# Reordering the opening of a two-layer mixture-of-experts kernel: shorter warming block, first dense product earlier, rows split from PSUM, activation tables loaded elsewhere

## The edit

The last warming block has 26 matmuls and not 62. The two transposes of the first chains stand each one place further forward, between the pooled product and an exponential. The first two router logits move from ahead of unit 0 to behind it, and the chains of sequences 2 to 7, with all that hangs on them by position (the bisection that finds the gate threshold, the gates), move by 0.9 units; so unit 0 stands directly behind the last exponential. `xsplit` reads the transposed rows from PSUM and not from the copy in SBUF (it still waits for the copy), and the bank is free once the split is done. Two one-element activations ask for the gelu tables, one behind the last exponential and one ahead of the first tile unit of layer 1.

```diff
-    "chains": -0.6,
+    "chains": 0.3,
...
-WARM = [52, 14, 10, 62]
+WARM = [52, 14, 10, 26]
...
-        PT = [-34.5, -33.5]
+        PT = [-35.2, -34.2]
...
-            misc.append((PB[b] + PD[1] if b > 1 else PT[b], ("pt", b), (p_ev, b + 1)))
-            misc.append((PB[b] + PD[4] if b > 1 else -32.0 + 0.5 * b, ("pl", b), (p_lc, b + 1)))
+            misc.append((PB[b] + PD[1] if b > 1 else PT[b], ("pt", b), (p_x, b + 1)))
+            misc.append((PB[b] + PD[4] if b > 1 else 0.4 + 0.05 * b, ("pl", b), (p_lc, b + 1)))
...
+        def gelu_table(act):
+
+            act.activation(junk[0:1, 0, 2:3], onesb[0:1, 0:1], ACT.Gelu)
+
+        at("act", US - 0.25, gelu_table)
...
-                link(dve, "dve", dve.tensor_scalar(o_h, pT[:, b % 2, :], XP, None, ALU.mult))
-                dve.scalar_tensor_tensor(o_l, pT[:, b % 2, :], XP, o_h, ALU.mult, ALU.subtract).then_inc(p_x, 1)
+                src = bank[mb[("pt", b)][0]][:, 0:256]
+                link(dve, "dve", dve.tensor_scalar(o_h, src, XP, None, ALU.mult))
+                dve.scalar_tensor_tensor(o_l, src, XP, o_h, ALU.mult, ALU.subtract).then_inc(p_x, 1)
...
                 if i == B - 1:
                     act.wait_ge(ld["g0"], 32)
+                    act.activation(junk[0:1, 0, 1:2], onesb[0:1, 0:1], ACT.Gelu_apprx_tanh)
```

## What the kernel has to compute

```python
def _L0_cond_ref(hidden, W1, b1, v, prompt_type_ids):
    attn_in = jnp.tanh(jnp.einsum('bsd,da->bsa', hidden, W1) + b1)
    scores = jnp.einsum('bsa,a->bs', attn_in, v)
    ...
    masked_scores = jnp.where(mask, scores[:, None, :], NEG_INF)
    p = jax.nn.softmax(masked_scores, axis=-1)
    cnt = jnp.sum(mask, axis=-1).astype(hidden.dtype)
    return jnp.einsum('bjl,bld->bjd', p, hidden) / cnt[..., None]

def _L0_ffn_ref(x, gate_weight, w1, b1, w2, b2):
    logits = jnp.einsum('bld,ed->ble', x, gate_weight)
    kth_val = jnp.sort(logits.reshape(-1))[B * L * CAPACITY - 1]
    gates = logits * (logits >= kth_val)
    h = jax.nn.gelu(jnp.einsum('bld,ehd->bleh', x, w1) + b1, approximate=True)
    y = jnp.einsum('bleh,edh->blde', h, w2) + b2.T[None, None]
    return jnp.einsum('blde,ble->bld', y, gates)

x = x + _L0_ffn_ref(_L0_cond_ref(x, ...), ...)
x = x + _L1_ffn_ref(_L1_cond_ref(x, ...), ...)   # exact gelu, top 2 of 8 experts
```

## Where the time went without the edit

| | |
|---|---|
| median of 3 runs | 358.28 us (357.68 to 358.92) |
| the profiled execution's own time | 359.5 us |
| span of that execution in the profile | 357.0 us |
| TensorE matmul busy (PE) | 341.8 us, 96% |
| VectorE busy (DVE) | 245.8 us, 69% |
| ScalarE busy (ACT) | 236.8 us, 66% |
| GpSimd busy (POOL) | 166.9 us, 47% |
| PE clock granted, 40 equal slices, tenths | 9998799999999999999999999999999999999999 |

### Its profile

How to read it: one execution, slowest core, us unless ns; L and a number is a source line. 1 busy time by engine, 2 the same in 40 slices (tenths; PEclk the granted TensorE clock), 3 DMA queues, 4 the chain that set the end, 5 groups by cost and what they waited for, 6 DMA issues and landing times. The chain is left out here.

```text
span 357.0 us, 7184 instructions
## 1 busy us (share of the span) xinstructions
PE 341.8 (96%) x2142; PEld 200.7 (56%) x2142; DVE 245.8 (69%) x728; ACT 236.8 (66%) x422; POOL 166.9 (47%) x167
## 2 busy tenths in 40 slices
PE   8997999999999999999989989989998999989994
PEld 6766664444444444545544535446897999534441
DVE  0356475777773768797978767547699897348774
ACT  2465357777777776578767756738686888666661
POOL 5499997300000775533884864740033410177720
PEclk9998799999999999999999999999999999999999
DMA  7659932530005664434454310121234422753321
GB/s 214 207 108 412 399 121 72 158 87 0 0 2 150 150 163 130 121 89 94 117 155 133 87 47 9 53 67 56 76 105 119 121 63 61 145 145 81 83 51 59
DMA packets 47231, 40.27 MB, mean 113 GB/s; under 512 B 7010, under 2 KB 41426, under 8 KB 47066
## 3 DMA queue, kind: packets, MB, share of 16 engines
q1 hardware_dynamic: 44600, 35.99, 35.5%
q0 software_dynamic: 1568, 3.18, 3.2%
q10 hardware_dynamic: 1026, 0.65, 0.6%
HBM read 28.14 MB, written 11.67 MB: 112 GB/s over the span
## 5 line engine op out<-in xcount | busy, mean ns | idle before, releaser
L725 DVE SCALAR_TENSOR_TENSOR l<-bank,h 128x512 f16<-128x512 f32 x118 | 80.2, 683 | 21.2 <-ACT h L713 19.0
L701 ACT ACTIVATE bank<-bank,b1f 128x512 f32<-128x512 f32 x80 | 52.9, 661 | 56.1 <-PE bank L618 56.0
L667 PE MATMUL bank<-h,w 128*128 128x512 f32 x160 | 82.6, 598 | 0.0
L788 POOL TENSOR_TENSOR acc<-acc,tmp 128x512 f32<-128x512 f32 x32 | 42.3, 1322 | 73.3 <-DVE tmp L766 61.4
L713 ACT ACTIVATE h<-bank 128x512 f16<-128x512 f32 x108 | 64.3, 595 | 3.7 <-PE bank L657 1.2
L701 ACT ACTIVATE h<-bank,b1f 128x512 f32<-128x512 f32 x80 | 55.0, 687 | 10.2 <-PE bank L618 9.4
L616 PE MATMUL bank<-xh,whl 128*128 128x512 f16 x128 | 48.8, 381 | 0.8 <-DVE l L725 0.6
L618 PE MATMUL bank<-xh,whl 128*128 128x512 f16 x128 | 48.7, 381 | 0.0
L617 PE MATMUL bank<-xl,whl 128*128 128x512 f16 x128 | 48.7, 381 | 0.0
L1887 POOL DMA_INDIRECT whl<-sorted_out,idx x24 | 23.3, 969 | 31.3 <-DMA sorted_out<-yo 24.3
L694 ACT ACTIVATE bank<-bank,b1f 128x256 f32<-128x256 f32 x76 | 30.6, 444 | 10.4 <-PE bank L595 8.4
(11 more groups left out here) (218 smaller groups left out, 660.2 us busy)
## 6 DMA issues: line engine op xcount, KB each, us to landing
Gs<-gates SPq DMA_DIRECT2D x40, 256.0 KB, 5.0
wraw<-in_w SPq DMA_DIRECT2D x16, 512.0 KB, 3.9
sorted_in<-zer SPq DMA_DIRECT2D x14, 448.0 KB, 6.7
wraw<-sorted_in SPq DMA_DIRECT2D x19, 128.0 KB, 2.2
sorted_out<-yo SPq DMA_DIRECT2D x19, 128.0 KB, 2.3
first<-in_xtm SPq DMA_DIRECT2D x1, 1024.0 KB, 8.8
mg<-in_gbc SPq DMA_DIRECT2D x8, 128.0 KB
w<-in_w SPq DMA_DIRECT2D x8, 128.0 KB, 2.3
```

The costliest lines, as they stand in the source:

```text
L667: pe.matmul(o[:, :], w2[:, e, j * 128:j * 128 + 128], h32[:, nfull[u] % NH, :], start=(c == 0), stop=(c == 3))\
L701: act.activation(o, bank[u % 4][:, :], ACT.Gelu if layer else ACT.Gelu_apprx_tanh, bias=b1f[layer][:, e * 4 + c:e * 4 + c + 1], scale=1.0 ...
L725: dve.scalar_tensor_tensor(l16[:, slot(u), :], bank[u % 4][:, :], HS, h16[:, slot(u), :], ALU.mult, ALU.subtract).then_inc(s_lo, 1)
L788: eng.tensor_tensor(a, a, tmp[:, i % NTMP, :], ALU.add).then_inc(s_acc, 1)
```

## A guess before measuring

TensorE, busy 96% of the span, was taken as the bound. 358.3 - 5.4 (router-logit wait and clock loss behind it) + 0.6 (new wait) = 353.5 us; predicted 353.6 us, range 351.3 to 357.6.

## On the chip

Faster: a run takes 0.7% less time than it did.

The changed kernel took 355.82 us (median of 7 runs, 355.21 to 356.69), against 358.28 us (356.88 to 360.67, 7 runs): a ratio of 0.993, with a 95% interval of 0.9905 to 0.9955. It is faster, by 2.5 us where 4.7 had been forecast (353.6 us).

A forecast was written before the change was run, and what follows sets the result against it.

The forecast's parts named there:

- the clock term: Behind the third router logit's wait, clock at 0.50 (34 to 38) and 0.71 (38 to 42): 2.0 plus 1.2 us regained.
- The wait itself: At 33.41 a router logit keeps TensorE waiting 2.16 us for a normalisation; the new order gives VectorE time, removing it.
- one new wait: The second router logit waits in its bank for sequence 2's normalisation, longest part 0.61 us; 0.6 us charged.
- The shorter warming block: Opening: 36 of 62 matmuls cut, some 2.1 us, counted as nothing; exponentials wait for selector rows landing at 15.5 us.
- the prediction's first sentence: TensorE is busy 96% of the span, so time saved on it in the opening should last to the end.
- The feared fall of the clock at the beginning: Likeliest failure: new idle time at 13.7 brings the clock down, costing 3.2 us, giving 356.7 us.
- the 1.8 of the forecast: After the shorter warming block ends near 13.7 us, TensorE stands idle for up to 1.8 us before the exponentials.
- The way to slower: Early idle halves the clock during exponentials (3.2 us), old router-logit wait and clock loss stay: 361 us; slower by over 0.3%: 0.08.
- The table load: The 1.28 us load goes off the first gelu, but TensorE did not wait for it.
- The gates: They come 0.9 units later in the new order and still have room.

## Looking back

### Why the prediction was right in direction and twice too large

**The main cause.** The kernel became faster because the new order takes TensorE's longest wait in the opening away: 2.16 us at the third router logit, which needed a PSUM bank that VectorE's normalisation freed late, and behind which the clock fell. The new order alone, with the warming block, the split and the table loads as before, took 355.95 us, a ratio of 0.9947 to the kernel before, beside 355.82 us and 0.993 for the whole change. With the old order and the wait kept but filled by 36 warming matmuls, the clock stayed at 1.00 from 34 to 42 us, where it had been 0.50 (its lower level, 1.2 of 2.4 GHz) and 0.71. A mean clock under 0.992 was seen in 15 of 53 executions of the kernel before, and in none of the 61 of kernels in which that wait is filled or gone: the idle time brings the clock down, in some executions. One long wait isn't needed for it, it seems: with the split from PSUM alone, which leaves four waits of at most 0.94 us in its place, 5 of 10 executions were under 0.992 too, though no trace shows where their clock fell.

**The step that was mis-sized most is the clock term, 3.2 us.** It was read from the one profiled execution (359.5 us, above the median), in which the granted clock fell behind the wait to 0.50 and 0.71, and over the first 60 us was 0.94, a loss of 0.06 x 60 = 3.6 us. Two things were wrong with it. That execution was taken for the usual one: its mean clock is 0.990, the mean of 31 executions of the same kernel is 0.992, with single ones from 0.987 to 1.000. And the loss was taken to vanish with its place. In the changed kernel the clock falls at the entry of layer 1, behind waits of 0.45 and 0.58 us that the kernel before has too: 0.57 from 236 to 240 us, and the lead over the kernel before (the start of a piece of work there minus its start in the changed kernel) goes from 4.11 to 2.54 us in that stretch. Span times missing clock gives 2.8 us as the mean of before and 1.7 us of after: the clock brought about 1.1 us, not 3.2. Filling the wait, which leaves the order as it was, took 0.7 us off the mean span, uncertain by 0.6. The Trainium skill ("TensorE: Matmul & The Clock Gate", Terms) puts the penalty at the throttled time times the share of pulses withheld; for the stretch at 0.57 that is an estimate of 4 x 0.43 = 1.7 us, and the lead lost there, 1.6 us, agrees.

**The wait itself was priced at 2.2 us less 0.6 for one new wait; it is worth 0.7 to 1.3 us.** The new order made three waits in the chains, not one: 0.87 us at the second router logit (0.6 had been charged), and 0.39 and 0.21 at transposes, together 1.47. It also took away two small ones that the sum had left out, 0.33 us at a pooled product and 0.28 at the product ahead of an exponential. TensorE's waits from 8 to 60 us in the kernel before:

```profile
PE bank L1164 <- DVE Gs L1190: 2.2, 1, 2.2
PE bank L1143 <- DVE L L1207: 0.3, 1, 0.3
PE bank L1128 <- ACT Gs L1239: 0.3, 1, 0.3
```

So 2.77 - 1.47 = 1.3 us remain. Traces say much the same: at dense unit 24, and from there to unit 120, the changed kernel leads the old order with its wait filled by 1.2 us (4.10 and 2.89 ahead of the kernel before), and by 1.3 (4.00 and 2.72) where the waits at the entry of layer 1 are filled in both. The mean spans of that last pair, with the mean clock at 0.998 in both, are 354.1 us for the old order and 353.5 for the new one: 0.7 us, uncertain by 0.6. The mean span fell by 1.9 us in all (355.92 to 354.06), so 0.7 to 1.1 us of it are the clock and 0.7 to 1.3 the waits. The rest of the measured 2.5 us lies outside the span (time minus span: 2.3 us before, 1.8 after); with the two later waits filled the changed kernel has 2.4 us there, so that part is not to be put down to the change.

**The shorter warming block was counted as nothing: right, for a reason that was half right.** The exponentials do wait for the selector rows, but these landed at 14.7 us and not at 15.5, so they began 0.8 us earlier. Part of that is the single execution: from issue to landing the rows took 6.3 to 7.1 us in the eight traces, and 6.3 is the changed kernel's. With 62 matmuls put back the kernel took 356.27 us (ratio 0.9941), and at unit 24 it led the kernel before by 4.24 us, against 4.10 with 26. The 0.8 us are still there at unit 16 and gone at unit 24; in between TensorE's weight loads wait up to 0.91 us for VectorE, and with the long block up to 0.56. So the prediction's first sentence, that time saved on TensorE in the opening lasts to the end, holds from unit 24 on and not before it. The feared fall of the clock at the beginning did not come: the idle time in front of the exponentials was 1.08 us, and 1.66 in the trace of the changed kernel with the two later waits filled, near the 1.8 of the forecast, and the clock stayed at 1.00 behind both. (The way to slower was added up to 361 us; its terms, 358.3 and 3.2, give 361.5.)

**The table load was off the path, as said.** It went from 27.16 to 24.38 us and the first gelu from 28.46 to 25.78, yet by the gelu of unit 3 the changed kernel led by 1.16 us only. The other one, ahead of the first tile, brought that gelu 0.6 us forward (the lead is 4.10 before it and 4.74 at it), and nothing of it is left at the ninth gelu of the tiles (2.53 us). The gates, 0.9 units later, had room, as far as the lead shows: from unit 24 to 120 it doesn't change.

**The split from PSUM is not part of the gain that can be measured.** In the old order, alone, it made the kernel slightly slower (358.89 us, ratio 1.0035, 1.0003 to 1.0067): it shortens the subtracting half on VectorE (a median of 0.71 us before, 0.42 after), but it holds the PSUM bank until the split is done, and TensorE waits 2.3 us for that at other places. In the new order it takes away a wait of 1.1 us in front of unit 0, but at unit 24 only 0.3 us of lead are left of this, the short block and the early table load together.

### What to carry to other kernels

A profile is one execution. Before a loss of clock goes into a sum, look at the mean clock of all executions: here single ones of one kernel ran from 0.987 to 1.000, and the profiled one was worse than the mean. A wait removed by reordering on shared buffers returns in part as smaller waits on the same buffers, so list the users of each buffer in the new order and price every one of them. And compare the same piece of work at many places along the two traces: a lead that is constant over 150 us shows that an early gain lasts, and the step where it drops names the place that gives it back.

### What the runs showed of the hardware that was not expected

- The same work with the same waits can leave the clock alone or bring it down. Before the first tile product, TensorE did the same in both traces (8-row matmuls for 1.98 us, transposes, waits of 0.45 and 0.58 us); from there on the clock was 1.00 in the kernel before and 0.57 over 4 us in the changed one. With both waits filled it still fell in the profiled execution of the changed kernel:

```profile
236.00:240.00 4.00, 4.00 (x24) 2.75 (x22) 1.03 (x3) 0.81 (x2) 0.00 (x0) 0.61 0.33 95
```

  The waits are thus not all of the cause there, though filling them took the mean clock from 0.9953 to 0.9982; what the 8-row matmuls do to it was not tried.
- VectorE's subtracting half of the split (128x256) took 424 to 1345 ns with both inputs in SBUF, and 424 to 425 ns, all eight of them, with one in PSUM. The Trainium skill ("SBUF — State Buffer", Who interferes with whom) says that a VectorE instruction with two SBUF inputs contends with a GpSimd instruction that reads SBUF. This case shows the spread but not that rule. GpSimd was 98% busy from 30 to 34 us, and the half that ran at 30.70 beside GpSimd's line 895 (which reads SBUF) took 1.14 us; but the one at 45.54 beside the same line (44.33 to 47.10) took 0.42 and was not held up, so something else counts as well, and what that is was not tried.
- The device time exceeds the span of the trace by 1.8 us in 19 of 53 executions of the kernel before and by 2.3 to 2.9 us in the others. The difference is up to nearly half of a gain of 2.5 us; spans compare better.
